# ScalarE's copy of sequence A's state sum ahead of sequence B's decay, and other counts of TensorE's filler products in the head

### What does this kernel compute?

```python
x = x + 0.5 * ffn(layernorm(x))
# mixer: recurrence, then attention
z = layernorm(x)
g = exp(-softplus(z @ Wg.T + bg))
M = g * M + k[..., None] * v[..., None, :]        # step by step over the rows
h = einsum('bhd,bhde->bhe', q, M)                 # the state sum
Q, K = l2norm(h @ Wq.T + bq), l2norm(h @ Wk.T + bk)
V = z @ Wv.T + bv
x = x + (softmax(Q @ K.T * softplus(temp)) @ V) @ Wo.T + bo
x = x + 0.5 * ffn(layernorm(x))
x = x + 0.5 * moe_attention(layernorm(x))
x = x + gated_linear_attention(layernorm(x))
x = x + 0.5 * moe_attention(layernorm(x))
```

### Which lines change?

B's decay moves on ScalarE from point 4 to point 5, where A's stage comes first: A's copy of the state sum then stands ahead of it. The fillers change in five places: ahead of A's first turn 22 for 12, ahead of B's 12 for 2, ahead of the second half of A's state sum 30 for 22, behind that sum 5 where none were (ahead of the wait for `hT`), and ahead of the turns of L605 40 for 52.

```diff
-B_FRONT_AT = {..., "scalar": (4, 4, 4, 4, 4, 30, 37, 38, 41, 44),
+B_FRONT_AT = {..., "scalar": (4, 4, 4, 4, 5, 30, 37, 38, 41, 44),
...
 def mixer_front_tensor(pe, k, s, n, at):
     yield at[0]
-    keep_clock(pe, k, (1, 7)[n], (12, 2)[n], fresh=True)
+    keep_clock(pe, k, (1, 7)[n], (22, 12)[n], fresh=True)
     turn_norm(pe, k, s, norm, n, n)
...
         if n == 0 and half == 1:
-            keep_clock(pe, k, PROJ_BANKS[0], 22)
+            keep_clock(pe, k, PROJ_BANKS[0], 30)
         sum_states(pe, k, s, proj[:, 0:T], n, half)
 
     yield at[10]
+    if n == 0:
+        keep_clock(pe, k, 7, 5, fresh=True)
     pe.wait_ge(s.hT_ready, n + 1)
...
     yield at[11]
     if n == 0:
-        keep_clock(pe, k, 1, 52)
+        keep_clock(pe, k, 1, 40)
     pe.wait_ge(s.q_parts, n + 1)
```

More of the change, by code:

```diff
@@ L68 @@
 TURN, RUN = 36, 100
-B_FRONT_AT = {"tensor": (4, 5, 6, 10, 10, 16, 18, 25, 30, 32, 36, 44, 44), "scalar": (4, 4, 4, 4, 4, 30, 37, 38, 41, 44),
+B_FRONT_AT = {"tensor": (4, 5, 6, 10, 10, 16, 18, 25, 30, 32, 36, 44, 44), "scalar": (4, 4, 4, 4, 5, 30, 37, 38, 41, 44),
               "vector": (1, 3, 7) + (14,) * 6 + (37, 38, 39, 41, 44, 44)}
```

### Where does the old version spend its time?

One profiled execution on the slowest core, in us unless ns is written; L12 is line 12 of the kernel. 1 busy time (PEld: TensorE's weight loads), 2 busy tenths in 40 slices (PEclk: granted clock), 3 DMA queues, 4 the chain that ended last, 5 costly groups with the idle time before them and its releaser, 6 DMA issues.

```text
span 285.1 us, 5142 instructions; the slowest of 8 cores (281.6 to 285.1 us)
## 1 busy us (share of the span) xinstructions
PE 259.4 (91%) x1921; PEld 197.7 (69%) x1921; DVE 209.9 (74%) x522; ACT 126.1 (44%) x360; POOL 56.4 (20%) x55
## 2 busy tenths in 40 slices
PE   8769699999989999999986998999869989999996
PEld 6458496457755667988664677886645879867795
DVE  3579659938766548867799577677996886797773
ACT  2154556841678962032793230427834204387000
POOL 5303032993100002110013313100133131000000
PEclk9999799999999999999999699999997999999999
DMA  6996000000009320000751200006711000075200
GB/s 160 326 331 214 0 2 0 3 0 2 0 5 221 76 66 11 2 0 2 163 139 40 37 0 2 0 1 132 170 25 52 2 0 2 24 190 123 60 2 18
DMA packets 7561, 18.57 MB, mean 65 GB/s; under 512 B 1072, under 2 KB 4592, under 8 KB 7280
## 3 DMA queue, kind: packets, MB, share of 16 engines
q1 hardware_dynamic: 7536, 18.24, 24.3%
HBM read 17.81 MB, written 0.43 MB: 64 GB/s over the span
## 4 chain that ended last, share of the span: by engine, by line
PE 62%; DVE 23%; issue 7%; ACT 4%; POOL 3%; POOLq 0%; DVEq 0%; ACTq 0%
PE bank L1177 15%; PE bank L191 7%; PE bank L1124 5%; PE bank L1126 4%; DVE all_states L476 4%; PE bank L1125 4%; DVE mixer_vaug L1291 4%; PE bank L816 3%; PE bank L1150 3%; PE bank L800 2%; DVE all_turned_place L1337 2%; PE bank L980 2%; PE bank L1163 2%; DVE mixer_probs L1329 1%; PE bank L495 1%
## 5 line engine op out<-in xcount | busy, mean ns | idle before, releaser
L1291 DVE COPY_PREDICATED mixer_vaug<-moe_onehot,bank 128x512 f32<-128x512 uint32 x64 | 45.1, 728 | 18.1 <-PE bank L1126 17.9
L1177 PE MATMUL bank<-all_pack_moe_o,all_turned_place 128*128 128x128 f32 x352 | 44.7, 278 | 1.4 <-DVE all_turned_place L1337 0.9
L1177 PEld LDWEIGHTS bank<-all_pack_moe_o,all_turned_place 128*128 128x128 f32 x352 | 41.5, 192 | 3.4 <-DVE all_turned_place L1337 1.7
L191 PE MATMUL bank<-all_clock_rows 128*128 128x256 bf16 x263 | 37.6, 292 | 1.1 <-POOL all_clock_rows L239 1.1
L1124 PE MATMUL bank<-all_experts_high,moe_n_high 128*128 128x512 f32 x64 | 31.3, 490 | 7.6 <-DVE mixer_vaug L1291 7.5
L1337 DVE TENSOR_TENSOR all_turned_place<-moe_masks,mixer_probs 128x512 f32<-128x512 bf16 x44 | 31.5, 739 | 8.7 <-PE bank L1177 8.3
L1231 ACT ACTIVATE all_turned_place<-bank,moe_top_gate 128x256 f32<-128x256 f32 x64 | 23.4, 418 | 22.9 <-PE bank L1150 22.7
L191 PEld LDWEIGHTS bank<-all_clock_rows 128*128 128x128 bf16 x263 | 25.9, 105 | 9.6 <-issue 2.9
L1222 ACT ACTIVATE mixer_probs<-mixer_probs,moe_minus_max 128x128 f32<-128x128 f32 x64 | 28.3, 444 | 5.1 <-DVE moe_minus_max L1303 5.0
L476 DVE TENSOR_TENSOR_SCAN all_states<-all_decay,all_states 128x256 f32<-128x256 f32 x32 | 28.2, 922 | 0.5
L1126 PE MATMUL bank<-all_experts_high,moe_n_low 128*128 128x512 f32 x64 | 26.0, 406 | 0.0
(11 more groups left out here) (212 smaller groups left out, 434.5 us busy)
## 6 DMA issues: line engine op xcount, KB each, us to landing
moe_masks<-masks_out SPq DMA_DIRECT2D x32, 256.0 KB, 6.0
all_pack_moe_v<-in_moe_v SPq DMA_DIRECT2D x1, 2048.0 KB, 17.9
all_pack_moe_o<-in_moe_o SPq DMA_DIRECT2D x1, 2048.0 KB, 22.6
moe_coefs<-coefs_out SPq DMA_DIRECT2D x16, 128.0 KB, 3.2
all_pack_mix_back<-in_mix_back SPq DMA_DIRECT2D x1, 640.0 KB, 9.2
all_pack_moe_front<-in_moe_front SPq DMA_DIRECT2D x1, 608.0 KB, 11.5
all_pack_mix_front<-in_mix_front SPq DMA_DIRECT2D x1, 581.5 KB, 7.3
all_pack_gla<-in_gla SPq DMA_DIRECT2D x1, 520.5 KB, 23.2
```

The source lines that it names most:

```text
L191: pe.matmul(k.bank[bank][:, T:2 * T], k.clock_rows[:, 0:P], k.clock_rows[:], start=fresh, stop=True, skip_group_check=True)
L1177: ins = pe.matmul(acc[:, t * C:(t + 1) * C], s.picked[g % 3][:, j, t * P:(t + 1) * P], w["moe_o"][:, p, e + j, :], start=(g == 0 and j == ...
L1291: dve.copy_predicated(s.values[:, t, :, :], s.onehot[:, t, :, e:e + 1].bitcast(U32).broadcast_to([P, EH, EK]), e_banks[j % 2][:, :].rearra ...
```

### What were the times without the change?

| what | value |
|---|---|
| time, median of 3 runs (lowest, highest) | 285.88 us (285.6, 286.92) |
| the profiled execution's own time | 286.9 us |
| its span on the slowest core, core 2 | 285.1 us, granted clock 0.976 |
| spans of cores 0, 3, 4 | 284.1, 284.4, 284.1 us, clock 0.982 each |
| spans of cores 6, 7 | 283.7, 283.4 us, clock 0.988 each |
| spans of cores 1, 5 | 281.6, 281.6 us, clock 0.994 each |
| busy share on core 2: TensorE, VectorE, ScalarE, GpSimd | 91%, 74%, 44%, 20% |
| fillers (L191) on core 2 | 263, 37.6 us busy |

### What happened to the run time?

Change in run time: -0.46%.

| | before | after |
|---|---|---|
| time, median of 7 runs (lowest, highest) | 286.33 us (285.6, 287.42) | 285.16 us (284.69, 285.38) |
| ratio, 95% interval | | 0.9954 (0.9938 to 0.997) |
| profiled execution: time, span of the slowest core | 286.9, 285.1 us | 285.16, 283.4 us |
| spans of the eight cores | 281.6 to 285.1 us | 280.8 to 283.4 us |

The change is faster by 0.46%. A few of the executions that follow, in which cores of one die or both ran at a lower mean clock, took 298 to 309 us; the ratios and the counts of spans leave them out. The forecast of 284.6 us stood on a median of three runs, 285.88 us; with four more runs of the kernel before, its median is 286.33 us.

A forecast was written before the change was run, and what follows sets the result against it. TensorE's order was taken to bound the kernel where the change acts. From gains of 0.8 to 1.1 us at full clock and 2.5 us on core 2, it took 1.3 us off 285.88 us: 284.6 us, between 283.0 and 286.3 us.

The forecast's parts named there:

- The copy 0.8 us earlier, and the parts with it: ScalarE's copy of A's state sum starts at about 30.55 us, 0.8 us earlier, and the chain to the parts follows.
- 12 fillers fewer take away 1.3 us, and the chain sets the end: Ahead of L605's turns: 12 x 0.11 = 1.3 us less at full clock, so fillers end before the parts are ready.
- The gain of 0.8 to 1.1 us at full clock: In the head, a core at full clock gains 0.8 to 1.1 us, which should pass to the end.
- 2.5 us on core 2, whose clock fell in the head: Core 2 lost clock at 32 to 36 us; it gains 40.86 - 38.3 = 2.5 us if it no longer falls.
- core 2's later drop near 164 us: The slowest core also lost clock near 164 us, untouched by the change; most cores do, and gain only the smaller part.
- The fillers added elsewhere fit into idle time: 8 take 0.9 us of the 1.10 us idle ahead of L495; 5 take about 0.55 us during the copy.
- The way to the other side, that a core takes one drop of the clock more: Later stretches shift against clock drops; one more costs 1.3 us, ending at about 286.4 us; chance of slower 0.08.
- A step of 1.3 us: Whole kernel: 1.3 us off the median of 285.88 us, giving 284.6 us.
- the forecast's two likely classes: Whole kernel's time: faster by over 0.5%, chance 0.45, or within 0.5%, chance 0.47.

The follow-up runs named there:

- the first four experiments: Against the kernel before: only B's decay moved, 284.88 us; only fillers changed, 286.29 us; whole change less norm-turn fillers, 285.21 us, or less state-sum fillers, 284.96 us.

### Why was the prediction right, and where it missed?

**The main cause.** ScalarE's copy of A's state sum no longer stands behind B's decay, which waited for VectorE's softplus sum (to 31.18 us on core 0 before, when the state sum had been done at 30.65 us). The copy starts 0.71 us after the second half of the state sum starts, for 1.49 us, and what hangs on it (query and key rows, norm, parts, turns, first score) comes 0.77 us earlier: the interval from the start of that half to the first score product is 11.62 us for 12.39 us. With only B's decay moved and all fillers as before (the reorder alone) the kernel took 284.88 us against 286.37 us of the kernel before beside it, ratio 0.995 (0.9933 to 0.9966); with all the filler changes and the decay left where it was it took 286.29 us, ratio 0.9998 (0.9986 to 1.001). The whole change has 0.9954 (0.9938 to 0.997).

**The copy 0.8 us earlier, and the parts with it: right.** 0.78 us at the copy; the parts were done 0.77 us earlier.

**"12 fillers fewer take away 1.3 us, and the chain sets the end": the second half right, the first worth nothing.** With 55 fillers and the reorder alone the turns start 8.60 us after the second half of the state sum, with 43 fillers 8.47 us. That 0.13 us is lost again, as the key parts come only at 9.01 us: the first score is at 11.62 us either way. The fillers start behind the query and key rows, so the reorder moved them forward too, and on a core at the full clock they never set the end by more than that.

**The gain of 0.8 to 1.1 us at full clock: the low end,** 0.77 us by the interval. It passed to the end as forecast. On core 0, from the first score to the end, it was 241.7 us before (284.1 - 42.40) and after (282.7 - 41.00), both with a mean clock of 0.982.

**2.5 us on core 2, whose clock fell in the head: the size nearly right, the weight wrong.** Before, cores 1, 2 and 5 had this drop. Core 1:

```profile
29.78 0.64 PE L495 MATMUL bank<-all_prod,all_pack_mix_back 128*32 128x256 f32 x8 [1.10 <-DVE all_prod L485]
...
43.71 0.50 PE L800 MATMUL bank<-mixer_first_turned 32*128 32x256 f32 x4
```

That is 13.93 us (13.92 us on core 2), and after the change no profiled core took over 11.62 us, so 2.3 us were to be had there. Core 2 was the slowest core of that execution, with two more drops later, and this is what the forecast built on. But cores 1 and 5, with the drop in the head alone, were its fastest; core 1 took 237.9 us from the first score to the end (281.6 - 43.71) against core 0's 241.7 us. Busy time by window, core 0 before (columns: TensorE, its weight loads, VectorE, ScalarE, GpSimd, granted clock, DMA share, GB/s):

```profile
208.00:212.00 4.00, 1.66 (x8) 1.19 (x7) 3.90 (x6) 0.73 (x2) 1.38 (x1) 0.82 0.11 36
212.00:216.00 4.00, 4.00 (x18) 2.14 (x18) 2.21 (x5) 0.73 (x2) 2.25 (x1) 0.50 0.38 98
```

and core 1 before, in the same windows:

```profile
208.00:212.00 4.00, 1.66 (x9) 0.93 (x7) 3.90 (x6) 0.74 (x2) 1.37 (x1) 1.00 0.18 61
212.00:216.00 4.00, 3.91 (x27) 2.64 (x26) 3.54 (x6) 1.87 (x6) 2.26 (x1) 1.00 0.22 71
```

TensorE was as little busy from 208 to 212 us on both, and only core 0 fell to 0.50, the 1.2 GHz level. Over 22 executions of the kernel before, timed beside the first four experiments, 50 of 176 core spans had a clock near 0.994 like core 1's and averaged 281.33 us; 83 were near 0.982 and averaged 284.15 us; 7 were near 0.976 like core 2's, at 285.1 us on average. Which of these spans had the drop in the head isn't known. The slowest core was one near 0.982 in 17 of the 22 executions and one near 0.976 in 4, so core 2's case was the rarer one.

With the filler changes alone no profiled core had the drop in the head, and of 88 spans none was near 0.976; but 53 were near 0.982, again at 284.15 us on average, and the time was 286.29 us against 286.37 us. With the decay moved and the old fillers, or 4 or 8 more, none of 24 profiled cores lost clock there either; TensorE's wait for the copy was 0.50 us in the first of these, for 1.26 us before. The Trainium skill, "TensorE: Matmul & The Clock Gate", Part 1, says of a kernel's start that the number of slow products differs from run to run with the phase in which the kernel meets the gate. These traces show a like spread in mid-kernel, between cores: in one execution the same program had the drop at 32 us on three cores and not on the other five. Where the forecast put core 2's later drop near 164 us it began at 155.6 us; the slice that reads 6 runs from 156.8 to 163.9 us and was taken one place too late.

**"The fillers added elsewhere fit into idle time": right at the full clock, missed at the lower one.** The 8 ahead of the second half of the state sum cut TensorE's wait there from 1.10 to 0.22 us, and with the 8 and the 5 left out the kernel took 284.96 us, ratio 0.995 (0.9932 to 0.9969), with the same 11.62 us. The ten more ahead of each norm turn had no term in the forecast. On two cores after, the clock fell at about 11 us, and 22 fillers took 3.92 us on core 3 for 2.56 us on core 0; A's norm turn then started at 15.17 us though the norm was ready at 13.96 us. Core 3 was the slowest of that execution, at 283.4 us; core 5, held up alike, was the fastest, at 280.8 us. With 12 and 2 fillers ahead of the two norm turns again the kernel took 285.21 us, ratio 0.9953 (0.9937 to 0.9969): no loss or gain can be told from the whole change.

**The way to the other side, that a core takes one drop of the clock more: not seen in the slowest cores.** Two cores lost clock at 11 us, but none of 56 core spans in the seven executions after had a mean clock below 0.982, where 7 of 176 had been near 0.976.

**The sum.** A step of 1.3 us was forecast; 1.17 us lies between the two medians of seven. It came out near partly by luck: the 0.5 us above the chain's 0.8 us were to come from the drop in the head, whose removal by fillers alone brought nothing, and some 0.4 us came in their place for which the forecast had no term. At 0.46%, with an interval of 0.3 to 0.62%, the result doesn't tell the forecast's two likely classes apart, over and within 0.5%.

With the decay moved and 8 more fillers ahead of the turns, which put the first score back to 12.41 us, the kernel took 286.07 us (ratio 0.9984, 0.9971 to 0.9997); with 4 more, at 11.98 us, 285.35 us (0.9963, 0.9951 to 0.9975). About two thirds of the gain are thus tied to the place of the first score: between the moved decay alone and 8 more fillers, 0.97 us of time (0.34% of 286.4 us) for 0.79 us of place, though the intervals of the two ratios are too wide to tell the two apart. The rest of 0.16% is open.

The profiled execution with the decay alone moved says where to look. Three of its cores:

```profile
core 1: 283.2 us, clock 0.982
core 2: 282.0 us, clock 0.988
...
core 4: 280.4 us, clock 1.000
```

Cores 5, 1, 0 and 6 started the first score at 40.81 to 41.26 us and had a mean clock of 0.982, cores 2, 3 and 7 at 41.52 to 41.83 us and 0.988, and core 4, the last there, at 42.27 us: it kept its full clock and ended first. So a few tenths of a microsecond in place go with another clock later on.

The four cores near 0.982 started the second half of the state sum at 29.20 to 29.64 us; the three of the kernel before (0, 3 and 4) did so at 30.01 to 30.17 us, and its cores that started at 29.73 to 29.87 us were those that lost clock at 32 us. From the first score to the end all seven took 241.6 to 242.2 us. What cores near 0.982 gained beyond 0.77 us thus came ahead of the state sum: with the decay moved, cores that start earlier have the place of the slowest. This is one execution of each kernel; that it accounts for the medians is argued, not shown.

### What carries over to other kernels?

Where an in-order engine serves two interleaved streams, look for an instruction of the less urgent one that waits, ahead of a ready one of the urgent stream; moving it one place was worth the whole gain here (0.5% alone, 0.46% with the fillers). Before counting a filler as cost, ask what its successor waits for: 12 fewer moved it by 0.13 us, because the operands came later. With the slowest of eight cores as the metric, price a clock drop by what the slowest core does over many executions: here the slowest core of the one profiled execution had the drop in the head, yet the filler changes alone, with which no profiled core had it, made the kernel no faster.

### What did the runs show of the hardware?

The added cost of a 128x256 bf16 filler at the full clock was (7.05 - 6.18) / 8 = 0.109 us, from 63 and 55 of them. The Trainium skill, "TensorE: Matmul & The Clock Gate", Part 1, gives columns over 2.4 GHz plus about 2.5 ns, an estimate of 0.109 us for 256 columns, and the trace agrees.

A core that loses clock early may be the fastest of eight: cores 1 and 5 before had one drop, in the head, and ended at 281.6 us, while core 0, with full clock in the head and drops near 156 and 210 us, ended at 284.1 us. Core 2, with the drop in the head and two more, was the slowest at 285.1 us.
